# First layer's attention scores: three rounded products per head on alternating halves of the array's rows, instead of two on all rows from doubled tiles

## The edit

The three tiles with doubled and stacked parts give way to four tiles `q0_hi`, `q0_lo`, `k0_hi`, `k0_lo`, each with both heads of a pair on their own 64 rows. ScalarE and VectorE each write a part in one operation over 128 partitions instead of two over 64. The copies of `k_hh` on VectorE and the zeroing of `k_l` are gone. TensorE does three products per head and chunk of query rows, each on 64 rows, with the two heads (the two row halves) in turn, and the scores of the two heads now lie in different banks of PSUM. In the first unit head 0 is done entirely before head 1, and the first maxima, exponentials and scaling go by head instead of by chunk. The transposes read the probabilities at the changed place.

```diff
@@ -148,9 +148,10 @@
         z_lo = carve("z_lo", [SRC, B, LEN], F32R)
 
 
-        q_hl = carve("q_hl", [2, 2, B, LEN], F32R)
-        k_hh = carve("k_hh", [2, 2, B, LEN], F32R)
-        k_l = carve("k_l", [2, 2, B, LEN], F32R)
+        q0_hi = carve("q0_hi", [2, B, LEN], F32R)
+        q0_lo = carve("q0_lo", [2, B, LEN], F32R)
+        k0_hi = carve("k0_hi", [2, B, LEN], F32R)
+        k0_lo = carve("k0_lo", [2, B, LEN], F32R)
 
 
         carve = carver()
@@ -246,7 +247,6 @@
         out_stored = sem("out_stored")
 
         zeros_set = sem("zeros_set")
-        k_l_zeroed = sem("k_l_zeroed")
         pads_set = sem("pads_set")
         masks_set = sem("masks_set")
 
@@ -256,7 +256,6 @@
         z_split = sem("z_split")
         q0_hi_ready = sem("q0_hi_ready")
         k0_hi_ready = sem("k0_hi_ready")
-        k0_doubled = sem("k0_doubled")
 
         w_ready = [sem(f"w_ready{k}") for k in range(3)]
         w_copied = [sem(f"w_copied{k}") for k in range(3)]
@@ -436,14 +435,17 @@
                 m, b = UNITS0[n]
                 k, slot = m % 2, n % 2
                 copied(f"q0_{m}")
-                pe.wait_ge(k0_doubled, m + 1)
-                for it in range(CH):
-                    for h in range(2):
-                        for t, kk in enumerate((k_hh, k_l)):
-                            mm = pe.matmul(ps_s[:, slot, it, h * LEN:(h + 1) * LEN],
-                                           q_hl[:, k, h, b, it * P:(it + 1) * P], kk[:, k, h, b, :],
-                                           start=t == 0, stop=t == 1)
-                    if n == 0 and it == 0:
+                copied(f"k0_{m}")
+                terms = ((q0_hi, k0_hi), (q0_lo, k0_hi), (q0_hi, k0_lo))
+                tiles = [(it, t, h) for it in range(CH) for t in range(3) for h in range(2)]
+                if n == 0:
+                    tiles = [(it, t, h) for h in range(2) for it in range(CH) for t in range(3)]
+                for i, (it, t, h) in enumerate(tiles):
+                    q, kk = terms[t]
+                    mm = pe.matmul(ps_s[:, slot, h, it * LEN:(it + 1) * LEN],
+                                   q[HALF[h], k, b, it * P:(it + 1) * P], kk[HALF[h], k, b, :],
+                                   start=t == 0, stop=t == 2)
+                    if n == 0 and i == 5:
                         mm.then_inc(first_scores, 1)
                 mm.then_inc(scores_ready, 1)
 
@@ -461,7 +463,7 @@
                         pe.wait_ge(pt_copied[jt], n)
                     for h in range(2):
                         for it in range(CH):
-                            at = (it * 2 + h) * LEN + jt * P
+                            at = (h * CH + it) * LEN + jt * P
                             mm = pe.transpose(ps_t[:, jt, (h * CH + it) * P:(h * CH + it + 1) * P],
                                               probs[:, n % 4, at:at + P], ident[:])
                     mm.then_inc(pt_ready[jt], 1)
@@ -507,7 +509,6 @@
             piece0("k", 0)
             for b in range(B):
                 piece0_v(0, b)
-            pe.wait_ge(k_l_zeroed, 1)
             for n in range(B):
                 scores0(n)
             piece0("q", 1)
@@ -924,29 +925,20 @@
                 return nc.vector.scalar_tensor_tensor(dst, src, scalar, hi.bitcast(F32), other_op, ALU.subtract)
 
 
+            def flat(t, m):
+                return t[:, m % 2].rearrange("p b l -> p (b l)")
+
             def copy_q0(m):
-                src, k = ready(f"q0_{m}"), m % 2
-                for h in range(2):
-                    dve.wait_ge(q0_hi_ready, m * 2 + h + 1)
-                    own, other = HALF[h], HALF[1 - h]
-                    ins = low(q_hl[other, k, h].rearrange("p b l -> p (b l)"), src[own], ALU.add,
-                              col_of("r_w_bias", m)[own], q_hl[own, k, h].rearrange("p b l -> p (b l)"))
-                copied(f"q0_{m}", ins)
+
+                src = ready(f"q0_{m}")
+                dve.wait_ge(q0_hi_ready, m + 1)
+                copied(f"q0_{m}", low(flat(q0_lo, m), src, ALU.add, col_of("r_w_bias", m), flat(q0_hi, m)))
 
             def copy_k0(m):
 
-                src, k = ready(f"k0_{m}"), m % 2
-                for h in range(2):
-                    dve.wait_ge(k0_hi_ready, m * 2 + h + 1)
-                    own, other = HALF[h], HALF[1 - h]
-                    ins = low(k_l[own, k, h].rearrange("p b l -> p (b l)"), src[own], ALU.mult, SCALE0,
-                              k_hh[own, k, h].rearrange("p b l -> p (b l)"))
-                copied(f"k0_{m}", ins)
-                for h in range(2):
-                    own, other = HALF[h], HALF[1 - h]
-                    ins = nc.vector.tensor_copy(k_hh[other, k, h].rearrange("p b l -> p (b l)"),
-                                                k_hh[own, k, h].rearrange("p b l -> p (b l)").bitcast(F32))
-                ins.then_inc(k0_doubled, 1)
+                src = ready(f"k0_{m}")
+                dve.wait_ge(k0_hi_ready, m + 1)
+                copied(f"k0_{m}", low(flat(k0_lo, m), src, ALU.mult, SCALE0, flat(k0_hi, m)))
 
             def copy_v0(m, b):
                 src = ready(f"v0_{m}_{b}")
@@ -954,23 +946,23 @@
 
             def row_max0(n):
                 dve.wait_ge(scores_ready, n + 1)
-                nc.vector.tensor_reduce(negmax[:, n % 4, 0:4], ps_s[:, n % 2].rearrange("p a (h l) -> p (a h) l", h=2),
+                nc.vector.tensor_reduce(negmax[:, n % 4, 0:4], ps_s[:, n % 2].rearrange("p h (i l) -> p (h i) l", i=CH),
                                         AX.X, ALU.max, negate=True).then_inc(max_ready, 1)
 
             def recip(n, heads):
                 dve.wait_ge(exp_done, n + 1)
                 nc.vector.reciprocal(rsum[:, n % 4, 0:heads], psum_row[:, n % 4, 0:heads]).then_inc(recip_ready, 1)
 
-            def first_row_max(it):
-
-                dve.wait_ge((first_scores, scores_ready)[it], 1)
-                nc.vector.tensor_reduce(negmax[:, 0, it * 2:it * 2 + 2], ps_s[:, 0, it, :].rearrange("p (h l) -> p h l", h=2),
-                                        AX.X, ALU.max, negate=True).then_inc((first_max, max_ready)[it], 1)
-
-            def first_recips(it):
-                dve.wait_ge((first_exp, exp_done)[it], 1)
-                at = slice(it * 2, it * 2 + 2)
-                nc.vector.reciprocal(rsum[:, 0, at], psum_row[:, 0, at]).then_inc((first_recip, recip_ready)[it], 1)
+            def first_row_max(h):
+
+                dve.wait_ge((first_scores, scores_ready)[h], 1)
+                nc.vector.tensor_reduce(negmax[:, 0, h * 2:h * 2 + 2], ps_s[:, 0, h, :].rearrange("p (i l) -> p i l", i=CH),
+                                        AX.X, ALU.max, negate=True).then_inc((first_max, max_ready)[h], 1)
+
+            def first_recips(h):
+                dve.wait_ge((first_exp, exp_done)[h], 1)
+                at = slice(h * 2, h * 2 + 2)
+                nc.vector.reciprocal(rsum[:, 0, at], psum_row[:, 0, at]).then_inc((first_recip, recip_ready)[h], 1)
 
             def first_normalize():
 
@@ -995,14 +987,10 @@
                                         ALU.subtract).then_inc(w_first_split, 1)
 
 
-            dve.wait_ge(zeros_set, 1)
-            nc.vector.tensor_copy(k_l[:].rearrange("p k h b l -> p (k h) (b l)"),
-                                  zeros[:, None, :].broadcast_to([P, 4, B * LEN])).then_inc(k_l_zeroed, 1)
             for s in range(SRC):
                 split_z(s)
                 split_first(s)
             dve.wait_ge(col_loaded, 16)
-            dve.wait_ge(k_l_zeroed, 1)
             copy_q0(0)
             copy_k0(0)
             copy_v0(0, 0)
@@ -1477,27 +1465,23 @@
 
             def copy_q0(m):
                 src = ready(f"q0_{m}")
-                for h in range(2):
-                    own = HALF[h]
-                    nc.scalar.activation(q_hl[own, m % 2, h].rearrange("p b l -> p (b l)"), src[own],
-                                         ACT.Identity, bias=col_of("r_w_bias", m)[own], scale=1.0).then_inc(q0_hi_ready, 1)
+                nc.scalar.activation(q0_hi[:, m % 2].rearrange("p b l -> p (b l)"), src, ACT.Identity,
+                                     bias=col_of("r_w_bias", m), scale=1.0).then_inc(q0_hi_ready, 1)
 
             def copy_k0(m):
                 src = ready(f"k0_{m}")
-                for h in range(2):
-                    own = HALF[h]
-                    nc.scalar.activation(k_hh[own, m % 2, h].rearrange("p b l -> p (b l)"), src[own], ACT.Copy,
-                                         scale=SCALE0).then_inc(k0_hi_ready, 1)
+                nc.scalar.activation(k0_hi[:, m % 2].rearrange("p b l -> p (b l)"), src, ACT.Copy,
+                                     scale=SCALE0).then_inc(k0_hi_ready, 1)
 
             def exps0(n):
                 act.wait_ge(first_max if n == 0 else max_ready, n + 1)
                 slot = n % 4
                 for j in range(4):
-                    it, h = divmod(j, 2)
+                    h, it = divmod(j, 2)
```

(2 more changed lines are left out.)

## The program it belongs to

```python
def _L0_xattn_ref(z1ss, u1ss, Wqkv0, Wqkv1, Winj0, Winj1, Wo, bo, r_w_bias):
    ...
        h = jnp.einsum('od,bdl->bol', Wq_list[i], z1ss[:, :, s:e])
        h = h + jnp.einsum('od,bdl->bol', Wi_list[i], u1ss[:, :, s:e])
    ...
    w_heads = jnp.concatenate(chunks, axis=2)
    q, k, v = jnp.split(w_heads, 3, axis=1)
    ...
    rq = q + r_w_bias[None, :, :, None]
    score = jnp.einsum('bndi,bndj->bnij', rq, k) * SCALE
    prob = jax.nn.softmax(score, axis=-1)
    attn_vec = jnp.einsum('bnij,bndj->bndi', prob, v)
    ...
    attn_out = jnp.einsum('od,bdl->bol', Wo, attn_vec) + bo[None, :, None]
    x = attn_out + z1ss
    ...
```

## Where the time went without the edit

| what | value |
|---|---|
| time, median of 3 runs | 264.79 us (264.71 to 264.89) |
| span of the profiled execution, slowest core | 264.0 us (cores: 257.7 to 264.0) |
| TensorE busy | 233.3 us (88%) |
| VectorE busy | 187.2 us (71%) |
| ScalarE busy | 159.3 us (60%) |
| GpSimd busy | 85.3 us (32%) |
| high part of the keys, ScalarE, 64x512, x16 | mean 0.59 us |
| low part of the keys, VectorE L924, 64x512, x16 | mean 0.69 us |
| low part of the queries, VectorE L924, 64x512, x16 | mean 0.75 us |
| copies of the keys' high part, VectorE L947, 64x512, x16 | mean 0.89 us, 0.69 us from 40 to 100 us |
| weight load of a score product, L443, 128x128 | mean 0.19 us from 40 to 100 us |
| share of the chain that ended last, DVE k_hh L947 and k_l L924 | 5% and 4% of the whole span |

### Profiler output for the unedited kernel

How to read it: one execution, slowest core, us unless ns; L and a number is a source line. 1 busy time by engine, 2 the same in 40 slices (tenths; PEclk the granted TensorE clock), 3 DMA queues, 4 the chain that set the end, 5 groups by cost and what they waited for, 6 DMA issues and landing times.

```text
span 264.0 us, 5280 instructions; the slowest of 8 cores (257.7 to 264.0 us)
## 1 busy us (share of the span) xinstructions
PE 233.3 (88%) x2058; PEld 192.1 (73%) x2058; DVE 187.2 (71%) x341; ACT 159.3 (60%) x428; POOL 85.3 (32%) x76
## 2 busy tenths in 40 slices
PE   8639998988989899999999999999998989886751
PEld 2529887877878778878788789887657878674540
DVE  4496978878887775337799994374976357999953
ACT  3534696969668675622558559108639338989910
POOL 7071245626364622342120215958211020000101
PEclk9986999999999999999999999999999999999995
DMA  6979225230600000000098000000000000000000
GB/s 148 303 249 327 100 84 161 120 119 2 248 2 0 2 1 0 2 0 0 5 324 304 12 0 2 0 2 1 0 2 2 0 1 2 0 2 0 4 20 22
DMA packets 4697, 17.03 MB, mean 64 GB/s; under 512 B 704, under 2 KB 2496, under 8 KB 4032
## 3 DMA queue, kind: packets, MB, share of 16 engines
q1 hardware_dynamic: 4672, 16.68, 19.1%
HBM read 16.42 MB, written 0.26 MB: 63 GB/s over the span
## 4 chain that ended last, share of the span: by engine, by line
PE 63%; DVE 24%; ACT 6%; issue 2%; DMA 2%; SPq 0%; POOLq 0%; ACTq 0%; POOL 0%; DVEq 0%
PE ps_w L417 8%; PE ps_s L443 7%; PE ps_s L606 6%; DVE k_hh L947 5%; DVE k_l L924 4%; PE ps_t L567 4%; PE ps_t L475 4%; DVE probs L1095 4%; PE ps_w L659 3%; PE ps_t L465 3%; DVE negmax L1103 3%; PE ps_w L429 3%; PE ps_w L668 3%; PE ps_s L621 3%; PE ps_s L668 3%; PE ps_w L497 2%
## 5 line engine op out<-in xcount | busy, mean ns | idle before, releaser
L1551 ACT ACTIVATE probs<-probs,negmax 128x128 f32<-128x128 f32 (+1 forms) x128 | 44.0, 418 | 15.4 <-DVE negmax L1103 15.1
L1718 POOL TENSOR_TENSOR probs<-probs,rsum 128x1024 f32<-128x1024 f32 (+1 forms) x16 | 29.5, 1842 | 51.6 <-DVE rsum L962 46.9
L1500 ACT ACTIVATE probs<-ps_s,negmax 128x256 f32<-128x256 f32 x64 | 29.5, 476 | 6.8 <-DVE negmax L967 5.9
L1558 ACT COPY pt<-ps_t 128x512 f32<-128x512 f32 x40 | 21.6, 581 | 13.9 <-PE ps_t L567 13.6
L1110 DVE RECIPROCAL sums_inv<-ps_s 64x128 f32<-64x128 f32 (+1 forms) x20 | 19.1, 956 | 15.3 <-PE ps_s L623 7.5
L1103 DVE TENSOR_REDUCE negmax<-probs 128x4 f32<-128x512 f32 (+1 forms) x40 | 26.6, 673 | 0.6
L443 PE MATMUL ps_s<-k_hh,q_hl 128*128 128x256 f32 x64 | 18.5, 318 | 8.9 <-DVE k_hh L947 8.9
L567 PE MATMUL ps_t<-ident,probs 128*128 128x128 f32 x160 | 21.9, 277 | 0.6 <-ACT probs L1551 0.6
L1482 ACT ACTIVATE q_hl<-ps_w,col 64x512 fp32r<-64x512 f32 x16 | 10.9, 683 | 18.2 <-PE ps_w L417 18.0
L567 PEld LDWEIGHTS ps_t<-ident,probs 128*128 128x128 f32 x160 | 17.9, 141 | 4.8 <-issue 2.4
L1095 DVE SCALAR_TENSOR_TENSOR probs<-ps_s,mask_t 128x512 f32<-128x512 f32 x24 | 16.4, 683 | 6.6 <-PE ps_s L699 3.8
(11 more groups left out here) (165 smaller groups left out, 586.5 us busy)
## 6 DMA issues: line engine op xcount, KB each, us to landing
w_raw<-w_dram SPq DMA_DIRECT2D x7, 768.0 KB, 5.8
m_w<-wm_dram SPq DMA_DIRECT2D x2, 2048.0 KB, 14.4
a_w<-wa_dram SPq DMA_DIRECT2D x2, 1024.0 KB, 11.5
row<-rows_dram SPq DMA_DIRECT2D x1, 1376.0 KB, 14.2
w_raw<-w_dram SPq DMA_DIRECT2D x3, 256.0 KB, 6.5
a_w<-wa_dram SPq DMA_DIRECT2D x1, 704.0 KB, 7.1
wo<-wo_t_dram SPq DMA_DIRECT2D x1, 512.0 KB, 14.7
z_raw<-x_dram SPq DMA_DIRECT2D x1, 256.0 KB, 3.3
```

The source lines that it names most:

```text
L1500: ins = nc.scalar.activation(probs[:, slot, j * LEN:(j + 1) * LEN], ps_s[:, n % 2, it, h * LEN:(h + 1) * LEN], ACT.Exp, bias=negmax[:, slo ...
L1551: ins = nc.scalar.activation(part, part, ACT.Exp, bias=negmax[:, n % 4, j:j + 1], scale=1.0)
L1558: nc.scalar.copy(pt[:, half, :], ps_t[:, half, :]).then_inc(pt_copied[half], 1)
L1718: nc.gpsimd.tensor_tensor(pv, pv, rsum[:, n % 4, first:4].unsqueeze(2).broadcast_to(list(pv.shape)), ALU.mult).then_inc(probs_ready, 1)
```

## Expected

TensorE was taken to set the first layer's pace, except where it stops for doubled keys. The sum was 264.8 - 6.5 (start) - 6 (loop stops) - 2 (scores) = 250.3 us; forecast 250.5, range 247 to 259.

## Measured

Change in run time: -3.3%.

The changed kernel takes 256.06 us (median of 4 runs, 255.78 to 256.72), where the kernel before takes 264.75 us beside it (median of 4, 264.51 to 264.89). The ratio is 0.9674, with a 95% interval of 0.965 to 0.9697: 3.3% faster. The profiled execution has a span of 254.9 us against 264.0 us.

What follows compares the result with a forecast made beforehand.

Steps and rivals of the forecast that it cites:

- no overlap of the row halves: Scores: the 12 half-height products run one after another, 1.43 us, 0.48 more; 258 us in all; overlap was held likelier.
- The start: First layer's start: without key copies, scores begin near 14.6 us instead of 19.61, later stops end earlier; about 6.5 us saved.
- The stop in the loop: Steady loop: scores no longer wait for keys beyond TensorE's 2.99 us of other work; 1.0 us a pair, six times, 6 us.
- The scores: Each unit's scores: 12 half-height products, row halves overlapping, take 0.72 us; 3 us less in all, 2 in the sum.
- my way to end slower: Scores: weight loads (0.19 us) cannot hide, 12 products take 3.7 us, 2.8 more in 14 units; about 291 us; slower 0.03.

## Review

### Why the prediction was right in direction, and 5.6 us too low

The forecast was 250.5 us, with a range of 247 to 259; the kernel takes 256.06 us instead of 264.75. That the time lies in the range is partly luck: the range reached so high for a doubt (no overlap of the row halves, 258 us) that did not come true, and it covered a cost that was not in the forecast.

**Main cause: TensorE no longer stops for doubled keys.** Before, VectorE copied the high part of the keys to the other half of the rows, and the scores waited for it. With only the products of the change (twelve on alternating row halves) and both the copies and the two-part preparation kept, the kernel took 265.69 us, 1.0014 of the old one (0.9983 to 1.0045): nothing gained. With the copies taken away as well it took 257.81 us (0.9708 of the old kernel beside it); with the preparation in single full-height operations too, 256.06 us (0.9674). So nearly all of the gain comes with the copies; the last step, under 1% in that order, is within the intervals of the two ratios. The two causes overlap: with the wider operations but the copies kept the kernel took 260.73 us (0.9819). In the loop a stop costs only what exceeds TensorE's other work of 3.0 us. From the key projection to the scores it was 3.76 us before, 3.42 with wider operations and copies, and without copies there was no stop. From the third unit's scores to the last of the layer the old kernel took 76.8 us, the same with only the new products, 75.0 with wider operations and copies, 72.2 without the copies and 71.9 in the changed kernel.

**The start: right in kind, too large in size.** I expected everything behind the first scores 6.5 us earlier. On the slowest profiled core it was 4.4 us at the scores of the third unit. On that core the copies (2.55 us each) are gone, and with them a pause of TensorE of 4.07 us after which its first scores ran at a clock of 0.50 (the 1.2 GHz level); they take 1.99 us, not 3.75. (3.75 us for 16 products is twice the 0.12 us a product of later scores, and not twice the 0.95 us of eight, as I wrote.) I had read this from the slowest core alone, and in that execution it was an exception: on the other seven cores of the old kernel one of the two copies took only 0.42 us, TensorE paused for 1.6 to 1.9 us, and the first scores took 2.1 to 3.2 us. Averaged over the cores, the third unit's scores came 2.8 us earlier. The Trainium skill, GPSIMD Engine Reference, section "Key points", says that GpSimd shares its SBUF interfaces with VectorE and contends with some of VectorE's instructions. The trace agrees: with the copies kept, one begun before GpSimd's splitting of weights took 0.42 us and the next, beside it, 2.49. Two more limits held the start back. On the slowest core of the changed kernel the second input landed at 8.62 us instead of 7.71, and the projections then ran at a granted clock of 0.50 until 15 us, so that the first scores began at 17.46 us, not at 14.6. (Four cores of the old kernel show that clock at the same place, which I could have seen; its slowest core does not.) On another core they did begin at 14.45 us, and there the next limit showed:

```profile
14.55 17.19 DMA w_raw<-w_dram
...
31.77 1.04 ACT w_hi L1463
32.81 0.49 ACT pt L1491
```

The weights of the fourth head pair land at 31.75 us; ScalarE rounds them and only then copies the turned probabilities for which TensorE waits. That core reached its last scores at 97.38 us, the slow one at 97.85: of its 3.0 us of head start at the first scores 2.2 were left at the third unit's, and 0.5 behind the wait for the transfer.

**The stop in the loop: right.** I counted 1.0 us a pair six times, as one ScalarE pass of 0.60 and one VectorE pass of 0.69 fit under 3.0 us of other work. The chain after has no wait for keys in the loop at all. By its pieces in the old kernel the six stops were worth 6.3 us, the last one somewhat more than the others, as TensorE has only 2.1 us of other work there.

**The scores: the step that failed.** I took 0.95 us to fall to 0.72 with overlapping halves, and gave "no overlap" as the doubt. The overlap is complete, pairs of products start at the same time every 0.12 us, and no weight load stands exposed between them, which was my way to end slower. But I left out that going from 128-row to 64-row products and back costs time. The product that enters, the one that leaves and the one behind it start 0.17, 0.09 and 0.10 us later than they did before, and scores and projection together take 2.53 us, 0.13 more than before and 0.36 more than I counted with. Over 13 units that is 4.7 us. My sum held only 2 of the 3 us that the overlap would have brought, so this term made it 3.7 us too low; the larger stops gave 0.3 of that back, and from the third unit's scores to the last the gain was 4.9 us where 8 was forecast (some 0.3 us of the 3.1 missing stays unassigned). The cost was shown from two sides. With the same products and the changes of height doubled in 11 units, each of these took 0.39 us more, the stretch from the third unit's scores to the last took 4.2 us more, and the kernel 259.57 us. With eight full-height products in place of the twelve, a unit took 0.15 us less and the kernel 253.24 us (they leave out the cross terms and add up both heads, so only their time counts); on cores without another wait the stretch from the third unit's scores to the last took 70.0 us where it is 71.9. The Trainium skill, TensorEngine Tiling (Array Packing), section "Key Properties", says that a change of tiling mode, unlike a change of tile, drains TensorE, and that different tiles load and multiply in parallel. The trace agrees with both: within the scores two weight loads and two products start at once, and where the height changes the next weight load starts together with its own product (both at 59.84 us), while elsewhere it starts 0.12 us ahead, with the product before.

**With less overlap** the change would have kept less: with all products of one row half before those of the other, 259.68 us. That is 3.6 us more, not the 8 that twelve full spacings would give, because half of the products still ran in pairs. A kernel without any overlap was not run, so the forecast of 258 us for it stays untested.

The sum as it came out, between the two profiled spans: 4.4 us at the start, 4.9 us from the third unit's scores to the last (forecast 6 + 2), nothing behind them; 9.1 us of the 14.5 forecast. So 2.1 us are missing at the start and 3.1 in the loop.

### What to carry to other kernels

Before removing work from an engine that feeds TensorE, measure from the end of the producing product to the start of the consuming one, and subtract the other work that TensorE has in between: only the excess can be won, and two savings on the same wait do not add up. Look at the start on every core and not on the slowest alone: what one core does there need not be what limits after the change. Half-height products on alternating row halves really run in pairs, but each excursion to 64 rows and back cost about 0.4 us here, so group them, and do not enter for fewer products than pay for it: here six paired spacings with it took 0.15 us more than eight full ones. Issue the two halves in strict alternation.

### What the runs showed of the hardware that I had not expected

- The cost of changing height stands in the spacings around it: 0.20 us instead of 0.03 from a transpose to the first 64-row product, 0.21 and 0.22 us instead of 0.12 on the way back. With TensorE's stop for the keys kept, it did not show in the time: a head pair took 11.83 us with the new products and 11.88 us with the old.
- Products of the two row halves overlap in part even when they are not issued in turn: with six of one half followed by six of the other, three pairs started together, and the twelve took 1.25 us.
- A 64x512 copy on VectorE took 0.42 us alone and 2.49 us beside GpSimd's subtraction of weights. A copy begun just before that subtraction still took 0.42 us.
- Cores of one execution differ by up to 5.4 us at the last scores before (101.5 to 106.9 us) and by 1.5 us after (96.3 to 97.8 us).
